# Reordering the opening of a fused attention and expert kernel

### What is the reference?

```python
xn = _layernorm(x)                                   # x: (32, 256, 128)
q, k, v = (xn @ W.T for W in (Wq, Wk, Wv))           # 16 heads of 8
k_pad = jnp.concatenate([last_k, k], axis=1)         # 63 initial keys, same for v
idx = jnp.arange(l)[:, None] + jnp.arange(64)[None, :]
scores = jnp.einsum('blhd,blwhd->blwh', q, k_pad[:, idx]) * dh ** (-0.5)
attn = softmax(scores, over the 64 keys of the window)
att = jnp.einsum('blwh,blwhd->blhd', attn, v_pad[:, idx]).reshape(b, l, d) @ Wo.T
# experts: 32 routed (64 hidden each), 1 shared of 128, on the same xn
sc = sigmoid(xn @ gate_w.T) + gate_bias
group_scores = top_k(sc.reshape(-1, 8, 4), 2)[0].sum(-1)
gmask = sum of one_hot(top_k(group_scores, 4)[1], 8)
masked = jnp.where(jnp.repeat(gmask, 4, axis=1) > 0, sc, 0)
tki = top_k(masked, 8)[1]; combine = weights of these 8, normalised, times 2.5
routed = einsum(silu(gate) * up * combine, w_down);  shared = the same without combine
return x + att + routed + shared
```

### Which lines change?

Six things move, all in the first third. On GpSimd the block 0 root (rstd) stands ahead of the last mask step. The transposes wait for each normalised tile, not for all four. The three steps of the group mask go from VectorE to GpSimd, between the third and the fourth clearing of the value tiles. ScalarE fills the first two heads of both sequences of the odd masks, and the DMA copies the even masks from there in runs of 2 KB, not from the mask in runs of 512 B; VectorE fills the other 14 heads. SyncE stores the parts, then the key initials, then fills the even masks. Finally some unit numbers shift by one (values 0, parts of block 1, weights 2 and 3), each value copy of block 0 is cut in two halves, and the load of weights 2 is issued at n = 2, not 0. The constant MAX_STEP becomes a table with the same steps (left out below).

```diff
     ATT_AT = {19: 0, 33: 1}
-    PARTS_AT = 7
+    PARTS_AT = 8
     COMBINE_AT = 6
-    HIGH_AT = {0: 1, 4: 2, 9: 3, 13: 4, 17: 5, 21: 6, 25: 7, 28: 8}
+    HIGH_AT = {0: 1, 5: 2, 10: 3, 13: 4, 17: 5, 21: 6, 25: 7, 28: 8}
     FIRST_WEIGHTED = 10
...
-    V_AT = {5: (0, 0), 6: (0, 1), 20: (1, 0), 21: (1, 1)}
+    V_AT = {6: (0, 0), 7: (0, 1), 20: (1, 0), 21: (1, 1)}
...
-        KEY_FILLS = (3, 2)
+        RUN_HEADS = 2
+        KEY_FILLS = (3, 1)
...
                     n = len(range(rows.start, rows.stop, rows.step or 1))
-                    sp.dma_start(KS[rows, 0, h0:h1, :, :].rearrange("p h s r -> p (h s) r"),
-                                 maskb[rows, :].rearrange("p (a r) -> p a r", a=1)
-                                 .broadcast_to([n, (h1 - h0) * SEQ, L])).then_inc(s_kmd, 16)
+                    sp.dma_start(KS[rows, 0, h0:h1, :, :].rearrange("p (a h) s r -> p a (h s r)", h=RUN_HEADS),
+                                 KS[rows, 1, 0:RUN_HEADS, :, :].rearrange("p (a h) s r -> p a (h s r)", a=1)
+                                 .broadcast_to([n, (h1 - h0) // RUN_HEADS, RUN_HEADS * SEQ * L])).then_inc(s_kmd, 16)
             def load_stacks(b, s):
...
                 if b == 0:
+                    sp.wait_ge(s_kid, 16 * len(sum(K_ROWS, ())))
                     sp.dma_start(KS[STACK, 0, :, s, 0:WIN], stacked(ki_dram)).then_inc(s_kis[s], 16)
...
             sp.dma_start(bias[:, :], gate_bias.rearrange("(a e) -> a e", a=1).broadcast_to([P, E])).then_inc(s_bias, 16)
-            sp.wait_ge(s_mask, 6)
-            fill_even_masks(0, H // 2)
-            fill_even_masks(H // 2, H)
             load_weights(1)
-            store_parts(0, 0)
+            store_parts(0, *range(NPART))
             sp.wait_ge(s_ki, 4)
                 store_rows(ki_dram, kip, a, K_ROWS[a], s_kid)
-            store_parts(0, 1, 2)
+            sp.wait_ge(s_kfirst, 1)
+            fill_even_masks(0, H // 2)
+            fill_even_masks(H // 2, H)
             sp.wait_ge(s_qfill, 2)
             sp.wait_ge(s_pst[0], 16 * NPST)
-            sp.wait_ge(s_kid, 16 * len(sum(K_ROWS, ())))
             for s in range(SEQ):
...
                     pool.tensor_tensor(pairs[:, :, i], four[:, :, x], four[:, :, y], ALU.add).then_inc(s_rg, 1)
+            def route_group_mask():
+                pool.wait_ge(s_rt, 1)
+                pool.tensor_scalar(GR[:, :, 0:NGRP], GR[:, :, 0:NGRP], TAKEN, None, ALU.is_equal).then_inc(s_rm, 1)
+                pool.wait_ge(s_rm, 1)
+                pool.tensor_tensor(MS[:, :, :].rearrange("p t (g a) -> p t g a", g=NGRP),
+                                   SB_[:, :, :].rearrange("p t (g a) -> p t g a", g=NGRP),
+                                   GR[:, :, 0:NGRP].rearrange("p t (g a) -> p t g a", a=1)
+                                   .broadcast_to([P, NTA, NGRP, E // NGRP]), ALU.mult).then_inc(s_rm, 1)
+                pool.wait_ge(s_rm, 2)
+                pool.tensor_scalar(flat(MS), flat(MS), 0.0, None, ALU.add).then_inc(s_rm, 1)
             def selection():
...
             mask_step(top_rows, WIN + first_q, -1, 1, 4)
+            pool.wait_ge(s_const, 1)
+            pool.wait_ge(s_mask, 5)
+            front_rstd(0)
+            pool.wait_ge(s_rstd, 1)
             pool.wait_ge(s_mask, 5)
                                base=M_ROW - ODD_END - 1, pattern=[[0, L]], channel_multiplier=-1).then_inc(s_mask, 1)
-            pool.wait_ge(s_const, 1)
             pool.wait_ge(s_rowq, 3)
             pool.wait_ge(s_mask, 6)
-            front_rstd(0)
             front_rstd(1)
...
             key_init_parts()
-            def values_cleared():
-                for u in range(SEQ * NQ):
+            def clear_values(u0, u1):
+                for u in range(u0, u1):
                     pool.memset(V[:, u, :], 0.0).then_inc(s_vz, 1)
+            def values_ones():
                 pool.wait_ge(s_vz, SEQ * NQ)
...
                 if n == 0:
-                    values_cleared()
+                    clear_values(0, 3)
+                    route_group_mask()
+                    clear_values(3, SEQ * NQ)
+                    values_ones()
                 if n == COMBINE_AT:
...
                 dst = before_bank["x", b]
-                pe.wait_ge(s_xn[b], 1)
                 for t in range(NT):
+                    pe.wait_ge(s_xn[b], t + 1)
                     last = nc.tensor.transpose(dst[:, t * P:(t + 1) * P], X[:, b * NT + t, :], ident[:, :])
...
                 nc.scalar.activation(flat(SC), before_bank["r", 0][:, 0:NTA * E], ACT.Sigmoid).then_inc(s_br, 1)
-            def values(b, s):
-                if b == 0:
+            def values(b, s, half):
+                if b == 0 and half == 0:
                     act.wait_ge(s_vz, SEQ * NQ)
                     nc.scalar.activation(diag, VI.rearrange("p (g i d) -> p i g d", g=NG, i=HG), copy)
-                else:
+                elif b > 0:
                     act.wait_ge(s_pv, NU * b)
                 earlier, later, whole = slice(0, WIN), slice(WIN, P), slice(0, P)
-                for w, rows, c, tokens in ((0, later, 0, earlier), (1, whole, 0, whole), (2, earlier, 0, later),
-                                           (2, later, 1, earlier), (3, whole, 1, whole)):
+                halves = (((0, later, 0, earlier), (1, whole, 0, whole)),
+                          ((2, earlier, 0, later), (2, later, 1, earlier), (3, whole, 1, whole)))
+                for w, rows, c, tokens in halves[half]:
                     diag = (V[rows, s * NQ + w, :].rearrange("p (i x) -> p i x", x=V_STEP)[:, :, 0:P]
                                                 .rearrange("p (g i d) -> p i g d", g=NG, i=HG), copy)
-                last.then_inc(used("v", b, s)[0], 1)
+                if half == 1:
+                    last.then_inc(used("v", b, s)[0], 1)
             def max_rows(b):
...
                                      .broadcast_to([P, (h1 - h0) * NT * 2, WIN]), copy).then_inc(s_qfill, 1)
-            def fill_odd_masks(s, h0, h1):
+            def fill_first_masks():
                 act.wait_ge(s_mask, 6)
-                nc.scalar.activation(KS[:, 1, h0:h1, s, :],
+                nc.scalar.activation(KS[:, 1, 0:RUN_HEADS, :, :].rearrange("p h s r -> p (h s) r"),
                                      maskb[:, :].rearrange("p (a r) -> p a r", a=1)
-                                     .broadcast_to([P, h1 - h0, L]), copy).then_inc(s_kmask[s], 1)
+                                     .broadcast_to([P, RUN_HEADS * SEQ, L]), copy).then_inc(s_kfirst, 1)
             def silu(n):
...
             fill_queries(0, H // 2)
+            fill_first_masks()
             act.wait_ge(s_wf, 16)
             nc.scalar.activation(qk_hi[:, :], WF[:, 0:2 * P], copy).then_inc(s_qkh, 1)
-            fill_odd_masks(0, 0, H // 2)
             front_high(0)
...
                 silu(n)
-                if n == 0:
+                if n == 2:
                     load_weights(2)
...
                     front_part2(1, 1)
+                if n - 1 in V_AT and V_AT[n - 1][0] == 0:
+                    values(*V_AT[n - 1], 1)
                 for use in beside[n]:
                     if use[0] == "v":
-                        values(use[1], use[2])
+                        values(use[1], use[2], 0)
+                        if use[1] > 0:
+                            values(use[1], use[2], 1)
                     elif use[0] == "c":
...
                 for t in range(b * NT, (b + 1) * NT):
-                    last = v.tensor_scalar(X[:, t, :], X[:, t, :], mv[:, t, 0:1], rstd[:, t:t + 1],
-                                           ALU.subtract, ALU.mult)
-                last.then_inc(s_xn[b], 1)
+                    v.tensor_scalar(X[:, t, :], X[:, t, :], mv[:, t, 0:1], rstd[:, t:t + 1],
+                                    ALU.subtract, ALU.mult).then_inc(s_xn[b], 1)
             def front_low(b):
...
                                            imm_value=TAKEN)
-                link(last)
-            def route_group_mask():
-                link(v.tensor_scalar(GR[:, :, 0:NGRP], GR[:, :, 0:NGRP], TAKEN, None, ALU.is_equal))
-                link(v.tensor_tensor(MS[:, :, :].rearrange("p t (g a) -> p t g a", g=NGRP),
-                                     SB_[:, :, :].rearrange("p t (g a) -> p t g a", g=NGRP),
-                                     GR[:, :, 0:NGRP].rearrange("p t (g a) -> p t g a", a=1)
-                                     .broadcast_to([P, NTA, NGRP, E // NGRP]), ALU.mult))
-                link(v.tensor_scalar(flat(MS), flat(MS), 0.0, None, ALU.add))
+                last.then_inc(s_rt, 1)
             def route_expert_tops():
+                dve.wait_ge(s_rm, 3)
                 for t in range(NTA):
...
             front_rest(0, 0)
-            fill_odd_masks(0, H // 2, 3 * H // 4)
+            fill_odd_masks(0, RUN_HEADS, RUN_HEADS + 4)
             front_rest(0, 1)
-            fill_odd_masks(0, 3 * H // 4, H)
```

(23 more changed lines are left out.)

### What did one profiled run look like?

How to read it: one execution, slowest core, us unless ns; L and a number is a source line. 1 busy time by engine, 2 the same in 40 slices (tenths; PEclk the granted TensorE clock), 3 DMA queues, 4 the chain that set the end, 5 groups by cost and what they waited for, 6 DMA issues and landing times.

```text
span 141.7 us, 4338 instructions; the slowest of 8 cores (140.0 to 142.0 us)
## 1 busy us (share of the span) xinstructions
PE 130.7 (92%) x1744; PEld 98.4 (69%) x1744; DVE 95.8 (68%) x217; ACT 90.9 (64%) x168; POOL 85.8 (61%) x112
## 2 busy tenths in 40 slices
PE   5999987499979999998989999999999998999990
PEld 5988854488757767674767777777776674777770
DVE  4887989965969986456556455577986547437351
ACT  7798755069946535659848797614536458887840
POOL 7867689800898696595764730843745833666630
PEclk9999999658999999999999999999999999999999
DMA  4999994888999810130003672900200000000003
GB/s 106 205 225 217 236 322 134 206 181 149 199 289 249 279 44 0 15 110 0 5 9 116 153 161 65 238 11 5 56 5 0 0 14 5 0 5 5 0 0 148
DMA packets 20848, 14.76 MB, mean 104 GB/s; under 512 B 6751, under 2 KB 18910, under 8 KB 20830
## 3 DMA queue, kind: packets, MB, share of 16 engines
q1 hardware_dynamic: 19822, 11.95, 36.5%
q10 hardware_dynamic: 1008, 2.56, 6.7%
HBM read 9.27 MB, written 3.77 MB: 92 GB/s over the span
## 4 chain that ended last, share of the span: by engine, by line
PE 72%; DVE 6%; DMA 6%; ACT 4%; issue 3%; POOL 3%; SPq 3%; POOLq 0%; ACTq 0%; DVEq 0%
PE pR L686 11%; PE pR L688 10%; PE pR L687 10%; PE pO L686 7%; PE pR L873 6%; PE pC L793 6%; DMA w_raw<-w_experts 6%; PE pO L687 5%; PE pO L688 5%; PE pF L850 5%; PE pF L756 5%; SPq L431 3%; PE pF L736 2%; DVE GR L1219 2%; POOL maskb L618 2%
## 5 line engine op out<-in xcount | busy, mean ns | idle before, releaser
L590 POOL TENSOR_TENSOR HL<-HID,HH 128x512 fp32r<-128x512 f32 x34 | 43.9, 1291 | 36.7 <-ACT HH L1072 36.7
L1064 ACT ACTIVATE SG<-pR 128x512 f32<-128x512 f32 x34 | 20.2, 597 | 34.2 <-PE pR L688 34.1
L686 PE MATMUL pR<-xh,gu_hi 128*128 128x512 f32 x68 | 30.6, 449 | 3.4 <-DVE HID L1268 2.9
L1268 DVE TENSOR_TENSOR HID<-pR,SG 128x512 f32<-128x512 f32 x34 | 23.4, 689 | 10.8 <-PE pR L688 9.4
L1278 DVE TENSOR_TENSOR HID<-HID,pC 128x512 f32<-128x512 f32 x32 | 21.9, 684 | 12.1 <-PE pC L793 12.1
L688 PE MATMUL pR<-xh,gu_lo 128*128 128x512 f32 x68 | 27.5, 405 | 0.0
L687 PE MATMUL pR<-xl,gu_hi 128*128 128x512 f32 x68 | 27.5, 404 | 0.0
L1072 ACT ACTIVATE HH<-HID 128x512 fp32r<-128x512 f32 x34 | 21.4, 628 | 0.0
L1080 ACT ACTIVATE PT<-pF 128x512 f32<-128x512 f32 x32 | 17.6, 597 | 5.4 <-PE pF L850 5.3
L1257 DVE TENSOR_REDUCE NM<-pF 128x5 f32<-128x480 f32 (+1 forms) x26 | 15.8, 644 | 5.3 <-PE pF L756 5.3
L686 PEld LDWEIGHTS pR<-xh,gu_hi 128*128 128x128 f32 x68 | 13.3, 196 | 7.9 <-issue 4.0
(11 more groups left out here) (131 smaller groups left out, 191.1 us busy)
## 6 DMA issues: line engine op xcount, KB each, us to landing
w_raw<-w_experts ACTq DMA_DIRECT2D x6, 384.0 KB, 4.6
QS<-q_dram SPq DMA_DIRECT2D x4, 384.0 KB, 6.7
KS<-k_dram SPq DMA_DIRECT2D x4, 384.0 KB, 8.2
KS<-k_dram SPq DMA_DIRECT2D x4, 288.0 KB, 8.7
k_dram<-KP SPq DMA_DIRECT2D x4, 256.0 KB, 6.4
w_raw<-w_experts SPq DMA_DIRECT2D x2, 384.0 KB, 7.4
KS<-maskb SPq DMA_DIRECT2D x2, 384.0 KB, 6.1
q_dram<-QP SPq DMA_DIRECT2D x2, 384.0 KB, 7.2
```

Source lines behind the costliest of these rows:

```text
L590: pool.tensor_tensor(HL[:, n % HH_SLOTS, :], HID[:, n % HID_SLOTS, :], HH[:, n % HH_SLOTS, :].bitcast(f32), ALU.subtract).then_inc(s_hl, 1)
L686: nc.tensor.matmul(dst, hi, m_hi, start=start, stop=False)
L1064: nc.scalar.activation(silu_at(n), gate_bank(n)[:, :], ACT.Silu).then_inc(s_sg, 1)
L1268: v.tensor_tensor(HID[:, n % HID_SLOTS, :], up_bank(n)[:, :], silu_at(n), ALU.mult).then_inc(s_h1, 1)
```

### How fast was the old version?

| what | value |
|---|---|
| time, median of 3 runs | 144.33 us (144.15 to 145.67) |
| time of the profiled execution | 144.65 us |
| span of the profiled execution, slowest core by the page | 141.7 us |
| spans of its cores | 140.0 to 142.0 us |
| busy: PE / DVE / ACT / POOL | 130.7 / 95.8 / 90.9 / 85.8 us |
| DMA packets, volume | 20848, 14.76 MB |
| packets under 512 B / under 2 KB | 6751 / 18910 |
| chain that ended last, share of PE | 72% |

### What was expected?

TensorE was taken to bound the kernel from 40 us on, so gains lay before that; the gain ends at the wait for the stacks, 37.1 to about 34, 3 us, giving 141.3 us, range 139.8 to 143.7 us.

### What happened to the run time?

Slower: a run takes 2.9% more time than it did.

| what | before | after |
|---|---|---|
| time, median | 144.47 us (4 runs) | 149.01 us (4 runs, 148.10 to 149.61) |
| ratio to before, of the means | 1 | 1.0293 (95% interval 1.0214 to 1.0372) |
| spans of the cores in the profiled execution | 140.0 to 142.0 us | 143.4 to 146.8 us |
| issue of the last store of block 0's parts begins | 19.8 us | 18.3 us |
| issue of that store ends | 20.3 us | 19.6 us |

The change makes the kernel 2.9% slower. The lower eight rows are medians over the eight cores, read from the timelines of the two profiled executions (ends of products are modelled, so one can lie just behind the next start).

What follows compares the result with a forecast made beforehand.

Steps and rivals of the forecast that it cites:

- The failed step: Before the first maxima: parts stored first, last store some 3 us sooner, masks give about 1 us back, stacks at about 34.
- The sum: Stack chain, key load done at 36.9 us: some 3 us sooner, about 1 us back, stacks put at about 34 us.
- the 37.1 us: TensorE's stop of 1.49 us for the stacked keys; moving it to about 34 us was the 3 us gain.
- The term that was right and worthless: Mask steps off VectorE: about 2 us of stall, perhaps 1.5 us of clock; TensorE at first maxima at about 32.5 us.
- The other side: Masks, key initials, chunk 2 load collide ahead of stacks: 39 us or later, clock falls, 147 us; slower by over 1%: 0.07.
- The root: Block 0's earlier root gives nothing: TensorE's warm-up runs from 1.52 to 9.17 us and the transposes come after it.

### Why was the prediction wrong?

**Main cause.** The change takes the copies of the even masks (1.28 MB) out of the first 14 us, where the DMA engines otherwise had little to do, and puts them just ahead of the stack loads, on which the first maxima wait. On core 4 the DMA share from 10 to 12 us fell from 1.19 to 0.00, the loads began at 26.2 us instead of 23.2, and the first maxima ran at 38.95 us instead of 35.06. With this move alone, the kernel before took 4.5% longer (interval 3.5 to 5.5%). With the copies starting at 5.9 us again, in the short runs and with the last mask step ahead of the root, and all the rest of the change kept, the loss was gone: ratio 0.994 (0.986 to 1.002). The place is only one part of it: with the copies put back ahead of the part stores but still taken from the filled heads of KS, they started at 8.3 us (on core 4 1.4 us of the delay came from the last mask step, now behind the root, and 1.1 us from the filling; neither was put back alone), the engines idled from 8 to 10 us (share 0.09 to 0.20), and 1.9% of loss stayed. And the turn in the issuing order is not what costs most: with the copies from 8.3 us and the key initials back between the stores of parts, the loads began at 26.2 us, as late as in the changed kernel, and the first maxima still ran 2.8 us sooner (36.3 against 39.1). What the late copies take is time of the DMA engines beside the loads. The 2 KB runs have a price in their source, which is ready 1.1 us later, and gave nothing back: at the late place, 512 B runs brought the first maxima at 38.6 us against 39.1.

**How it adds up, on core 4.** The maxima came 3.89 us later (38.95 against 35.06). From there to the transposed maxima it took 22.53 us instead of 20.50, 2.03 us more, with the clock at 0.50 from 36 to 44 us and 512-column matmuls of 0.63 instead of 0.39 us. The rest took 0.42 us less. 3.89 + 2.03 - 0.42 = 5.50 us, the difference of the spans, 145.5 and 140.0 us.

**The failed step.** The step that failed is the order of the transfers. The prediction put the stacks at about 34 us, because the last store of parts would go out 3 us sooner and the masks, now between the stores and the loads, would take only 1 us back. Both numbers were wrong, and the stacks came at 39.1 us. The issue of the last store began 1.5 us sooner (18.3 against 19.8, medians) and ended 0.6 us sooner (19.6 against 20.3): the stores were issued more slowly than before, and why stays open. The copies took 3.8 us of issue on core 4, and their transfers then shared the engines with the loads. The prediction read the masks as work added ahead of the loads and did not ask what the engines would do at the place that they left. The stretches before had the answer: a DMA share of 0.88 between 5 and 10 us and over 1 from 15 us on, with nothing to send but the masks and the weights until the parts are ready at 12 us.

The sum had two slips besides. By its own terms, 36.9 us less 3 and plus 1, the stacks come at 34.9 and not at about 34. And the 37.1 us from which it took its gain of 3 us were those of the latest of the eight cores; the median of the first maxima was 35.3 us. With the copies at 5.9 us the last store did begin 3.5 us sooner and the first maxima ran at 33.6 us, near the number forecast, and the time was 0.6% lower (0.2% higher to 1.4% lower), not 2%.

**The term that was right and worthless.** The group mask on GpSimd brought TensorE to the first maxima at 32.4 us (forecast about 32.5), and its clock no longer fell between 20 and 32 us. The prediction said that the gain would end at the wait for the stacks, and it did; by the end nothing of it is left that can be told from noise: moved alone in the kernel before, the group mask changed the time by 0.1% (-0.8 to +1.0%), with a new stop of 2.2 us in front of the maxima. Put back on VectorE in the changed kernel, it left the time at 3.3% above the kernel before (2.5 to 4.2%), with a stop of 2.8 us instead of 6.6.

**The other side.** The strongest way to slower was named: masks, key initials and the load of weights 2 collide ahead of the stacks, these land at 39 us or later, the clock falls, 147 us. The arrival and the clock came so, 39.1 us and 0.50; the time was 2 us worse than that, 149.0 us. Only the masks were needed for it, as the kernel before with the masks alone moved late shows. The other two were tried where the masks were copied early: with that alone the ratio was 1.019, with the load of weights 2 at its old place as well 1.016, and with the key initials at theirs 1.021, and the three intervals overlap. Its chance, 0.07, was far too small for a path that had no slack at all: before, the first maxima began the moment TensorE got there, and one core already waited 1.5 us.

**The root.** The earlier root was said to give nothing. The q and k products of block 0 begin at 10.7 to 12.3 us after and at 10.6 to 11.1 before; so nothing was won. On core 1 they begin 1.4 us later than before (12.34 against 10.94): its last step of the normalising took 1.36 us beside a product on GpSimd, and no such step took over 0.78 us on the other cores. And the earlier root had a price that the prediction left out: the last mask step came behind it, at 6.7 us instead of 5.4 on core 4, and the even masks can't be copied before it.

The Trainium skill, TensorE: Matmul & The Clock Gate, Part 1: The HAM clock gate, says that the engine's clock has two levels, 1.2 and 2.4 GHz, the lower one after idling. The traces agree: granted clock 0.50 behind the stop, starts of 512-column matmuls 0.43 us apart there and 0.23 us apart elsewhere.

### What carries over to other kernels?

A transfer that nobody waits for yet is cheapest where the DMA engines would idle, not next to its use: before moving one, read the DMA share of the place it leaves, not only of the place it goes to. A larger run of a copy is worth nothing if its source is ready later, and here copies in runs of 512 B landed within 0.4 us of those in runs of 2 KB. When a stop on one engine is taken away, look at the next wait on its path first; if that has no slack, the gain turns into idle time there, and a stop of 5 us or more here always cost clock afterwards.

### What did the runs show of the hardware?

The clock's price behind a stop differs from core to core. With only the group mask moved, stops of 0.5 to 3.1 us, five of eight cores went on at 20.5 us from the first maxima to the transposed maxima, as before, with a granted clock of 1.00 from 36 to 40 us; the other three took 21.5 to 22.5 us, at 0.50 to 0.68; in the changed kernel, with stops of 5.3 to 7.6 us, all eight took 21.9 to 22.6 us.

A small VectorE instruction can be held up by GpSimd's clearing, and not only for one of its instructions. Before, the group mask's first step, 64 columns, took 2.1 to 2.6 us on the eight cores, and on each it ended within 0.1 us of the end of eight clearings in a row of 0.55 us each, whenever it had begun. (On one core of one later kernel, the changed one with masks early and this step on VectorE, it took 1.14 us and ended between two clearings.) On core 7 it ran from 22.71 to 24.84 us beside

```profile
20.79 4.00 POOL L643 MEMSET V<- 128x544 f32 x8
```

The same step took 0.39 us on GpSimd itself. The Trainium skill, GPSIMD Engine Reference, in its table of specifications, says that the two engines share their SBUF interfaces and contend in VectorE's 2-port modes or with two SBUF inputs; the rows fit a step in such a 2-port mode, as it has one input in SBUF, but no row names the mode and no run took the clearing away.

SyncE's issue of a transfer is not of fixed length: the same store of parts took 0.62 us before and 2.67 us after, on core 4 (issued at 19.10 and at 15.80 us), and copies of the even masks 0.60 to 1.88 us each on core 1 after.
